# Two expert layers behind two attentions: roots by ln, exp and a Newton step, ranks in another PSUM bank, late rows and slots one or two loops earlier

**Profiler page.** One profiled execution on the slowest core, in us unless ns is written; L12 is line 12 of the kernel. 1 busy time (PEld: TensorE's weight loads), 2 busy tenths in 40 slices (PEclk: granted clock), 3 DMA queues, 4 the chain that ended last, 5 costly groups with the idle time before them and its releaser, 6 DMA issues.

```text
span 641.9 us, 15198 instructions
## 1 busy us (share of the span) xinstructions
PE 528.6 (82%) x4931; PEld 438.2 (68%) x4931; DVE 461.9 (72%) x1320; ACT 350.9 (55%) x894; POOL 341.8 (53%) x459
## 2 busy tenths in 40 slices
PE   3088999999999989977597989999986474849995
PEld 2046666666667666654497989999875363849995
DVE  6477777877998799755676776555897967775672
ACT  2014557555655565544374846666756573825762
POOL 2104444444377546664754777778762552554555
PEclk9659999999999999996698999999996675998998
DMA  6563444444444444417331323324853122444320
GB/s 169 107 150 78 108 109 106 104 98 105 93 110 128 116 91 112 97 39 292 82 80 50 95 81 96 89 76 122 257 204 98 50 75 84 124 146 113 97 78 20
DMA packets 59531, 69.44 MB, mean 108 GB/s; under 512 B 9241, under 2 KB 50657, under 8 KB 57148
## 3 DMA queue, kind: packets, MB, share of 16 engines
q1 hardware_dynamic: 51744, 53.01, 32.0%
q0 software_dynamic: 7168, 14.77, 6.9%
q10 hardware_dynamic: 540, 0.69, 0.6%
HBM read 45.31 MB, written 23.67 MB: 107 GB/s over the span
## 4 chain that ended last, share of the span: by engine, by line
DVE 17%; PE 17%; issue 7%; POOL 6%; DVEq 3%; ACT 1%; DMA 1%; SPq 0%; ACTq 0%; POOLq 0%
PE h_ps_e L1863 7%; PE y_ps_e L1873 6%; POOL expert_rows L1273 5%; DVEq L1420 3%; DVE wb_e L1424 3%; DVE x L1497 1%; DVE xn_e L1526 1%; PE l_ps_e L1947 1%; PE xT_ps_e L1851 1%; DVE stats L1501 1%; DVE yt_e L1430 1%; DVE stats L1535 1%; DVE rxr L1531 1%; ACT hT_e L1709 1%; PE h_ps_e L1930 1%
## 5 line engine op out<-in xcount | busy, mean ns | idle before, releaser
L616 DVE TENSOR_REDUCE mx<-max_ps 128x2 f32<-128x512 f32 (+1 forms) x192 | 128.3, 688 | 48.4 <-PE max_ps L277 46.3
L1709 ACT ACTIVATE hT_e<-h_ps_e,wb_e 128x128 f32<-128x128 f32 x448 | 122.4, 388 | 29.6 <-PE h_ps_e L1863 28.8
L457 ACT ACTIVATE pT<-sc_ps 128x1536 f32<-128x1536 f32 x64 | 92.9, 1452 | 76.0 <-PE sc_ps L305 75.6
L1424 DVE COPY wb_e<-wpack 128x1156 f32 x112 | 84.0, 792 | 51.5 <-issue 40.5
L1863 PE MATMUL h_ps_e<-xT_e,wb_e 128*128 128x128 f32 x896 | 115.8, 285 | 2.0 <-ACT hT_e L1709 1.1
L1863 PEld LDWEIGHTS h_ps_e<-xT_e,wb_e 128*128 128x128 f32 x896 | 110.5, 201 | 3.6 <-ACT xT_e L1700 1.7
L1873 PE MATMUL y_ps_e<-wb_e,hT_e 128*128 128x128 f32 x896 | 110.0, 276 | 1.8 <-DVE yt_e L1430 1.7
L1873 PEld LDWEIGHTS y_ps_e<-wb_e,hT_e 128*128 128x128 f32 x896 | 105.4, 193 | 2.2 <-DVE yt_e L1430 2.2
L1273 POOL DMA_INDIRECT expert_rows<-yt_e,go_e x72 | 79.1, 1098 | 32.4 <-issue 19.1
L862 POOL TENSOR_TENSOR turn<-eps 128x1 f32<-128x1 f32 x64 | 12.4, 194 | 141.5 <-ACT pT L457 141.4
L58 POOL DMA_INDIRECT expert_queues<-rxr,rseats x64 | 66.5, 1039 | 26.0 <-issue 17.1
(11 more groups left out here) (277 smaller groups left out, 933.6 us busy)
## 6 DMA issues: line engine op xcount, KB each, us to landing
wpack<-in_wpack SPq DMA_DIRECT2D x2, 4112.0 KB, 15.2
parts_scratch<-parts SPq DMA_DIRECT2D x16, 384.0 KB, 2.7
xt_e<-expert_queues SPq DMA_DIRECT2D x40, 129.0 KB, 2.2
xt_e<-expert_queues SPq DMA_DIRECT2D x72, 64.5 KB, 2.0
wpack<-parts_scratch SPq DMA_DIRECT2D x24, 192.0 KB
kst<-parts_scratch SPq DMA_DIRECT2D x24, 192.0 KB
qst<-parts_scratch SPq DMA_DIRECT2D x72, 64.0 KB
wpack<-parts_scratch SPq DMA_DIRECT2D x63, 64.0 KB
```

The costliest lines, as they stand in the source:

```text
L457: nc.scalar.activation(pT[u][:], sc_ps[:].rearrange("p a s -> p (a s)"), ACT.Exp, scale=float(DH) ** -0.5).then_inc(probs_ready, 1)
L616: nc.vector.reduce_max(mx[:, s, h0:h0 + n], max_ps[:, (k + 1) % 2, :].rearrange("p (h k) -> p h k", h=n), axis=AX.X).then_inc(unit_reduced, 1)
L1424: nc.vector.tensor_copy(wb[i % 4][:, s, :], wpack[:, bass.ds(es[s], 1), :].rearrange("p a f -> p (a f)")).then_inc(w_ready, 1)
L1709: last = nc.scalar.activation(hT[i % 2][:, s, c, :], h_ps[h_bank(i)][:, s, c * RT:(c + 1) * RT], ACT.Relu, bias=wb[i % 4][:, s, FF + c:FF ...
```

**Timings so far.**

| | us |
|---|---|
| median of 3 runs | 647.6 (645.21 to 650.58) |
| the profiled execution | 643.63, its span 641.9 |
| attention, blocks 0 to 15 | to about 307 of the span |
| layer 0's expert loops | 312.8 to 474 |
| bridge, slots 0 to 16 | 456.8 to 542 |
| layer 1's expert loops | 541.8 to 635.3 |

**Reference program.**

```
x = x + causal_attention(layernorm(x))     # 16 heads of 8, softmax
x = x + moe_top2(layernorm(x))             # 8 experts 128-512-128, relu, softmax over the two picked
x = x + linear_attention(layernorm(x))     # Q, K, V of width 64; energy = K^T V; (Q energy) sqrt(3/64) Wo
x = x + moe_top1(layernorm(x))             # 8 experts; row of argmax, times its probability
```

**Patch.** Every `Sqrt` becomes `Ln` (with the epsilon as bias) and `Exp` with scale −0.5, both on ScalarE with a wait between them, and VectorE's reciprocal becomes a Newton step of three operations on that result; a function-table set that holds both is loaded once at the start, and all dummy activations go. Where the standard deviation itself is needed (`SCALED` groups), a fourth operation makes it, and `join_terms` waits for it.

The ranks of the first three `LATER` groups go to `y_ps[0]`, those of the last two stay; `second_product` waits for no seats; the rank of group 0 waits for layer 0's last result, and the first `second` of layer 1 for three seats.

The late rows: both first `turn_rows` in loop 0, ScalarE's first `take_rows` ahead of `relu(0)`, logits in loop 2, both picks in VectorE's loop 3, `rank_late` in loop 4 ahead of `second(3)`, seats in loop 4, `find_rows` of phase 1 in loop 5, scatters behind `give(2)` to `give(5)`.

The slots begin at loop 32, and what is tied to `SLOT` moves with them; pieces are read back one loop earlier. `landed` goes. The table of layer 1's first phase is made after slot 14, all of the second phase's in `second_work(2)`; the eight tail stores stand behind the load of loop 42.

```
+def refine_rstd(nc, link, t, tt):
+    ntmp, rstd = t["ntmp"], t["rstd"]
+    link(nc.vector.scalar_tensor_tensor(out=ntmp[:, 0, tt], in0=ntmp[:, 3, tt], scalar=EPS, in1=rstd[:, tt], op0=ALU.add, op1=ALU.mult))
+    link(nc.vector.scalar_tensor_tensor(out=ntmp[:, 0, tt], in0=ntmp[:, 0, tt], scalar=-0.5, in1=rstd[:, tt], op0=ALU.mult, op1=ALU.mult))
+    link(nc.vector.scalar_tensor_tensor(out=rstd[:, tt], in0=ntmp[:, 0, tt], scalar=1.5, in1=rstd[:, tt], op0=ALU.add, op1=ALU.mult))
...
# attention: route_deviations, standard_deviations (the same form), prologue, route_inverse
-                nc.scalar.activation(ntmp[:, 4, first:first + n], ntmp[:, 3, first:first + n], ACT.Sqrt, bias=t["eps"][:]).then_inc(r_std_ready, 1)
-                nc.scalar.activation(idle[:], t["eps"][:], ACT.Exp)
+                nc.scalar.activation(ntmp[:, 4, first:first + n], ntmp[:, 3, first:first + n], ACT.Ln, bias=t["eps"][:]).then_inc(log_ready, 1)
+                act.wait_ge(log_ready, g + 3)
+                nc.scalar.activation(rstd[:, first:first + n], ntmp[:, 4, first:first + n], ACT.Exp, scale=-0.5).then_inc(r_rstd_ready, 1)
+                nc.scalar.preload_act_table_set("natural_log_exp_and_others")
-                dve.wait_ge(r_std_ready, g + 1)
-                link(nc.vector.reciprocal(rstd[:, first:first + n], ntmp[:, 4, first:first + n]))
+                dve.wait_ge(r_rstd_ready, g + 1)
+                refine_rstd(nc, link, t, slice(first, first + n))
...
-    SLOT, RING = 33, YRING
+    SLOT, RING = 32, YRING
+        def ranks_of(g):
+            bank = y_ps[0] if g < 3 else h_ps[1][:, 1, 256:512]
+            return bank[:, 0:(LATER[g][1] + 1) * E].rearrange("p (j e) -> p j e", e=E)
# GpSimd
-                if 3 <= i < 7:
-                    for m in range(5 * (i - 3), 5 * (i - 2)):
+                if 2 <= i < 6:
+                    for m in range(5 * (i - 2), 5 * (i - 1)):
...
-            scatter(1, 0, 4)
-            landed(LATER[1][0] + 4)
-            scatter(1, 4, 8)
...
+            for g in range(1, 4):
+                scatter(g, 0, LATER[g][1])
             give(NI1)
-            landed(LATER[4][0])
-            scatter(4, 0, 4)
-            landed(NT)
+            scatter(4, 0, LATER[4][1])
# SyncE
-                for c in {31: (0, 1), 32: (2,), 33: (3,), 34: (4,), 35: (5,)}.get(i, ()):
+                for c in {31: (0, 1), 32: (2, 3), 33: (4,), 34: (5,)}.get(i, ()):
-                if NI1 + 5 <= i < NI1 + 7:
-                    for e in range(4 * (i - NI1 - 5), 4 * (i - NI1 - 4)):
+                if i == NI1 + SECOND[1][0] - 1:
+                    for e in range(E):
# VectorE
+            def scaled(n, first, k, std):
+                tt = slice(first, first + k)
+                dve.wait_ge(rstd_ready, n + 1)
+                refine_rstd(nc, link, t, tt)
+                if std:
+                    nc.vector.scalar_tensor_tensor(out=ntmp[:, 4, tt], in0=ntmp[:, 3, tt], scalar=EPS, in1=rstd[:, tt],
+                                                   op0=ALU.add, op1=ALU.mult).then_inc(std_ready, 1)
...
                 if i == 3:
+                    choose_first()
+                    choose_second()
+                if i == 4:
+                    seat_late()
+                if i == 5:
                     find_rows(nc, dve, t, link, PHASES[1], 0, E, False, True, 2)
-                if i == 4:
-                    choose_first()
-                if i == 5:
-                    choose_second()
-                if i == 6:
-                    seat_late()
...
                     count_rest(nc, t, link)
-                if i == 3:
                     find_experts(nc, t, link, SECOND[1], 2 * NI1, E, True, True)
-                if i == 4:
                     find_rows(nc, dve, t, link, SECOND[1], 2 * NI1, E, True, True, 5)
...
                 if i == 14:
                     count_whole(nc, t, link, 0)
-                if i == 15:
                     find_experts(nc, t, link, SECOND[0], 2 * NI1, E, False, False)
                     find_rows(nc, dve, t, link, SECOND[0], 2 * NI1, E, False, False, 4)
+                if i == 15:
                     dve.wait_ge(t["packs_loaded"], 64)
# ScalarE, loops
+                if i == 0:
+                    take_rows(0)
                 relu(i)
-                if i < len(CUTS):
-                    take_rows(i)
-                if i == 4:
+                if i < 2:
+                    take_rows(i + 1)
+                if i == 2:
                     second_rows(0, GT // 2)
# TensorE
+                if i == NI1:
+                    pe.wait_ge(seated, 3)
...
-                for g in choices(i - 1):
-                    pe.wait_ge(seated, g + 1)
...
                 if g:
                     pe.wait_ge(seated, g)
-                out = rank_ps[:, 0:(n + 1) * E].rearrange("p (j e) -> p j e", e=E)
+                else:
+                    pe.wait_ge(y_ready, NI1)
+                out = ranks_of(g)
...
+                if i == 4:
+                    rank_late()
```

More of the change, by code:

```diff
@@ L501, in standard_deviations @@
                 act.wait_ge(var_ready, n)
-                nc.scalar.activation(ntmp[:, 4, tiles], ntmp[:, 3, tiles], ACT.Sqrt, bias=t["eps"][:]).then_inc(std_ready, 1)
+                nc.scalar.activation(ntmp[:, 4, tiles], ntmp[:, 3, tiles], ACT.Ln, bias=t["eps"][:]).then_inc(log_ready, 1)
+                act.wait_ge(log_ready, n)
+                nc.scalar.activation(rstd[:, tiles], ntmp[:, 4, tiles], ACT.Exp, scale=-0.5).then_inc(rstd_ready, 1)
             def prologue():
+                nc.scalar.preload_act_table_set("natural_log_exp_and_others")
                 act.wait_ge(eps_ready, 1)
-                nc.scalar.activation(idle[:], t["eps"][:], ACT.Sqrt)
+                nc.scalar.activation(idle[:], t["eps"][:], ACT.Ln)
                 act.wait_ge(ones_ready, 1)
@@ L564, in _, with link @@
         def _(dve):
+            done = [0]
+            def link(ins):
+                done[0] += 1
+                ins.then_inc(r_step, 1)
+                dve.wait_ge(r_step, done[0])
             def token_stats(first, end, closes):
@@ L1539, in join_terms @@
                 tt = slice(first, first + n)
+                dve.wait_ge(std_ready, 1 + [(first + n - 1) // TPS < a + k for a, k in SCALED].index(True))
                 link(nc.vector.tensor_tensor(lg[:, tt, :], terms[:, tt, E:2 * E], over_e(ntmp[:, 4, tt]), ALU.mult))
@@ L1720, in second_rows @@
                 return nc.scalar.copy(rxr[:, LATE + lo:LATE + hi, 1, 0:D], rxr[:, LATE + lo:LATE + hi, 0, 0:D])
-            def prepare(function, column):
-                nc.scalar.activation(turn[:, column:column + 1], t["eps"][:], function)
             def take_products():
@@ L1742, in weigh, with inverse_deviations @@
                     nc.scalar.mul(back[:, 0, place_of(j), :], back[:, 0, place_of(j), :], gates[:, 0, j:j + 1]).then_inc(weighed, 1)
-            def deviations(n, first, k):
+            def inverse_deviations(n, first, k):
                 act.wait_ge(var_ready, n + 1)
-                nc.scalar.activation(ntmp[:, 4, first:first + k], ntmp[:, 3, first:first + k], ACT.Sqrt, bias=t["eps"][:]).then_inc(std_ready, 1)
+                nc.scalar.activation(ntmp[:, 4, first:first + k], ntmp[:, 3, first:first + k], ACT.Ln, bias=t["eps"][:]).then_inc(log_ready, 1)
+                act.wait_ge(log_ready, n + 2)
+                nc.scalar.activation(rstd[:, first:first + k], ntmp[:, 4, first:first + k], ACT.Exp, scale=-0.5).then_inc(rstd_ready, 1)
             def take_xg(i):
@@ L1785, in slot @@
                 if i - 1 in routed:
[L1786 to L1788 removed]
+                    inverse_deviations(root_routed(i - 1), *LATER[routed[i - 1]])
                 for c in ahead.get(i, ()):
@@ L1801, in slot @@
                     weigh_choice(g)
-                    if g < len(LATER) - 1:
-                        prepare(ACT.Sqrt, 2 * g + 1)
             act.wait_ge(var1_ready, 1)
-            nc.scalar.activation(ntmp[:, 4, ts], ntmp[:, 3, ts], ACT.Sqrt, bias=t["eps"][:]).then_inc(std1_ready, 1)
+            nc.scalar.activation(ntmp[:, 4, ts], ntmp[:, 3, ts], ACT.Ln, bias=t["eps"][:]).then_inc(log_ready, 1)
+            act.wait_ge(log_ready, 1)
+            nc.scalar.activation(rstd[:, ts], ntmp[:, 4, ts], ACT.Exp, scale=-0.5).then_inc(rstd1_ready, 1)
             take_xT(0)
```

78 lines of the change are left out of this document (26 added, 52 removed).

**Estimate beforehand.** It took TensorE to bound attention and the expert loops, VectorE the bridge, with GpSimd's scatters in the chain of waits. Terms +1.3 −5.7 +3.0 +4.9 −4.5 −0.3 −6.1 made −7.4: median 640.2 us, range 631 to 650.

**Effect.** Faster: a run takes 1.4% less time than it did.

The changed kernel takes 640.18 us in the median of 4 runs (638.43 to 640.42), the kernel before 648.84 (645.21 to 650.58): a ratio of 0.9861, 95% interval 0.9833 to 0.9888. The time is what was forecast (640.2). The profiled executions differ by less than the medians, 643.63 against 640.42: that of before was faster than all its other runs. From this trace to that one the difference is −3.2, and my sum of terms read from the first was −7.4. So the terms need a look of their own.

A forecast was written before the change was run, and what follows sets the result against it.

The forecast's parts named there:

- the case that I thought likeliest: Whole kernel: the forecast of 640.2 us and its surroundings, given a chance of 0.45.
- Start and attention: Start and three routing blocks of attention: the longer root costs +0.7 and +0.6, together +1.3 us.
- Late rows and slot 0: Layer 0 into the bridge: earlier late rows and GpSimd scatters bring slot 0 forward from 456.84 to 451.2, −5.7 us.
- My two marks: Signs against the forecast: GpSimd starting the late rows after 345 us, or slot 0 beginning later than 455 us.
- The extra loop: Bridge: one more loop of layer 0 done beside the slots, hidden by nobody, +3.0 us (bounds 0 and +4).
- Newton in the bridge: Slot 0 to layer 1: nine refined roots cost +4.1, plus 0.8 for holds beside GpSimd, +4.9 us.
- Rival A: Bridge: Newton operations held beside GpSimd's adds in all nine roots cost +16.7, making 652.0 us; chance 0.09.
- Ranks: Bridge slots: ranks in their own bank end the product's wait for seats, −4.5 us (bounds 0, −6.5).
- Table loads: Bridge: removing ten ScalarE table loads of 1.28 us gains only −0.3 us, since VectorE ends the stretch.
- Into layer 1: End of bridge and layer 1: earlier tables and loads, fewer GpSimd waits, −6.1 us (bounds 0 and −8).
- Rival D: All roots: tables still switched, two loads of 1.28 us at each root, making 654 us; chance 0.03.

The follow-up runs named there:

- no_newton: Changed kernel without the three VectorE operations that refine the root, leaving ScalarE's Ln and Exp alone; 632.6 us, ratio 0.9752 to the kernel before.
- slot33: Changed kernel with the bridge's slots beginning at loop 33 as before, instead of 32; 640.0 us, ratio 0.9862 to the kernel before.
- sqrt_back: Changed kernel with the roots of before (Sqrt, one reciprocal, dummy activations that load tables); 637.8 us, ratio 0.9822 to the kernel before.
- loads_back: Changed kernel with five pairs of dummy Sqrt and Exp activations behind roots in the bridge, giving 22 table loads; 653.9 us, ratio 1.0071 to the kernel before.
- plain_spread: Changed kernel without the refining operations and with the last phase's rows found one loop after its experts; 632.75 us, ratio 0.9749 to the kernel before.

**Why the prediction was right, and where it was not.**

The forecast held: 0.9861 for 0.9886 (640.2 over 647.6), and the case that I thought likeliest. Step by step:

- *Start and attention, +1.3: too small.* TensorE's first score product came 0.5 later, which single traces do not settle: it stands at 31.51 to 31.80 in the three with Sqrt and at 31.27 to 32.82 in the nine with the refining. Two of the three routing blocks are 1.1 to 1.2 longer, +2.3 where I had +0.6 for three, so some +2.8 in all. The blocks are shown by `no_newton`, where they are 16.0 again. I took VectorE's 48 of 60 us as room, but in a routing block it stands between TensorE's score products. The refining is 0.6 there for the reciprocal's 0.2, and the four routed rows behind it take 2.85 us together in the first of the two blocks, for 1.83 before and 1.82 without the refining; why they take longer is not shown. That average over a stretch hid the one place where VectorE is the end.
  The waits of TensorE in one such block, before (170 to 187) and after (173 to 191): us in all, times, longest.

```profile
PE max_ps L274 <- DVE mx L616: 1.0, 1, 1.0
```

```profile
PE max_ps L282 <- DVE mx L635: 2.0, 2, 1.0
```

- *Late rows and slot 0, −5.7: right.* Stage I is 5.6 to 6.3 shorter; late rows as before cost 4.8. With the slots from 33 it is only 2.5 to 3.1 shorter, so about half of the −5.7 is the earlier slot, which the next term takes back. My two marks, "wrong if GpSimd starts after 345, slot 0 later than 455", were both broken (345.77, 455.54) with the mechanism intact. They were given in time of the span and took in all that attention did.
- *The extra loop, +3.0: right* (3.3 by `slot33`).
- *Newton in the bridge, +4.9: right in the main* (4.1 to 5.5 in stage II). Rival A's long hold occurred once there, because its condition, an add of GpSimd beside the operations, was met once. `no_newton` takes three operations out of a root and puts no reciprocal back; at my 0.20 each, nine roots are 5.4, with the 0.8 for holds 6.2, so the term was high rather than low. In the root before slot 0, at 453.21, three operations take 0.48, 0.65 and 0.37 us, two of them beside an add: stage I is 2.1 shorter without them, but only 0.2 with the roots of before.
- *Ranks, −4.5: right* (5.3): about 2.5 in stage III, 0.2 to 1.6 in II and 1.4 to 1.9 in IV. VectorE's idle time before the sums of the bridge (groups by line, 455 to 541), before and after:

```profile
L1531 DVE TENSOR_TENSOR rxr<-l_ps_e,x 128x256 f32<-128x256 f32 x15 | 6.3, 418 | 9.4 <-PE l_ps_e L1947 9.3
```

```profile
L1535 DVE TENSOR_TENSOR rxr<-l_ps_e,x 128x256 f32<-128x256 f32 x15 | 6.2, 411 | 3.8 <-PE l_ps_e L1944 3.8
```

- *Table loads, −0.3: this step failed.* I read that VectorE ends the stretch and put ScalarE's 12.8 us at nothing. VectorE works 40 of 50 us there, yet between its operations it waits for products that need ScalarE's copies (7 waits, 9.3 us in 455 to 541), so a load of 1.28 in front of a copy can stand on the path. How often it does was not read load by load. The runs give 3 to 4.5 for all 19, by the estimate above.
- *Into layer 1, −6.1: wrong in parts, its size between two readings.* Stages III and IV are 8.4 to 8.6 shorter, 2.5 of it in III and some 1.6 in IV by the ranks, which leaves about 4.4; the single edits give 4.2 + 7.1. The lists with the stores gave 4.2 where I had 4.9. The waits of GpSimd that went (1.81 in the earlier trace rows) I had inside −1.2, and undoing them alone costs 7.1, of which the trace shows 5.1. The failed sentence is "Tile 36 arrives some 3 us earlier, but its weight copies follow the same VectorE work". TensorE's timeline shows the opposite: tile 36 arrives last, 6.95 us after TensorE is ready before, 4.01 even now. I had read GpSimd's wait once, in its own rows, and not asked who waits for tile 36.

So the errors were of both signs: attention 1.5 dearer, table loads some 3 to 4 and GpSimd's waits some 4 to 6 better than costed. Yet the total is only 1.5 us from mine. The single edits, undone one at a time, add up to 4.8 + 5.3 + 4.2 + 7.1 − 2.7 = 18.7 us, and all together gave 8.9. Part of that gap is plain in stage III: there GpSimd's waits, the ranks and the roots of before put back 5.1, 2.5 and 1.2, 8.8 us in all, while the kernel before has only about 4.6 more than the changed one (means of two traces). It looks as if some of these waits hid behind one another before, but no run undoes two of them together. Stage II is 5 to 6.5 us longer in the changed kernel, by the roots (3.8 in `sqrt_back`) and the loop beside the slots (3.3). What the waits of GpSimd cost alone in the kernel before was not tried and stays open, and so does the rest of the gap. Right in its total, then, partly by luck in the terms.

By the rule of the Trainium skill ("SBUF — State Buffer", on who interferes with whom) every overlap of such an operation with a GpSimd operation that reads SBUF is a hold. With GpSimd's adds the traces agree: 28 of the 31 operations beside one took 0.35 to 1.47 us. Rival A failed on the number of overlaps, not on the rule. On table loads the Trainium skill ("ScalarE: Activation LUTs", what ACT_TABLE_LOAD costs) gives about 1.28 us for the load and 1.38 for a drain, 2.66 together. The load agrees with the rows; a drain does not show: in `loads_back` a load from 491.07 to 492.35 begins 0.01 us after one activation has ended, and the next starts at 492.37. At 13.5 us for 22 loads, that kernel shows 0.6 of time for each.

**What to carry to other kernels.**

Before a wait is priced from its own row, follow it to the engine that resumes last: the share of busy time named VectorE here, and the end of the bridge was GpSimd's. The chain of waits can miss such an engine, as it did before, so read also what the last reader waits for and the timeline of whoever feeds it. An engine with room on average can still be the end in one block or in front of one copy; loads of a table cost about half their length in `loads_back`. When an operation is feared to be held, count first how often it will run beside the other engine's. And give the marks of a prediction as times from the beginning of their stage.

**What the runs showed of the hardware.**

- A preloaded table that has both Ln and Exp serves only while nothing else loads one: after a Sqrt and an Exp, each Ln and each Exp of a root loaded again (12 loads of 1283 ns in `loads_back`). Rival D was near.
- In two traces the record of the clock can't be right in the first block: `slot33` and `plain_spread` show 1.00 between 32 and 44 us, the changed kernel 0.50, and the same products take 0.63 us in all three. From 60 us on such products take 0.38 (a 128x512 score product, in `slot33`). Durations tell more than that column.
- Kernels with GpSimd's waits for landed scatters were faster when profiled than in their other runs: 643.63 and 646.64 against medians of about 649, 643.08 against 646.5, 651.82 against 652.2. The last differs by next to nothing. Most of the kernels without them were within 2 us on either side, one 3.5 under. Why was not found; it is one reason why two traces may show less than two medians.
- A VectorE operation of 0.17 us with two inputs in SBUF took 0.35 to 1.47 us in 28 of 31 cases when it ran beside an add of GpSimd, and 0.24 or less in 260 of 270 others (nine traces, 455 to 541 us).
